# The turn of k placed behind the turn of q in the bank of the weighted values, and the heads multiplied in the middle of VectorE's step

### Which function is being tuned?

```python
x  = x + layernorm(attention(layernorm(x)))     # softmax(8 * qn @ kn.T + slope*bias, causal) @ v, then @ Wout
xd = quantise(layernorm(x)); wd = quantise(weight)   # nearest value of a 6-bit grid, scale = max|block| / 7.5
x  = x + layernorm(xd @ wd.T + bias)
```

### Which lines change?

The turned k goes into ps_heads instead of a bank of ps_work. TensorE turns it directly behind q, ahead of the projection, and weighs the values only when k's low part has been taken from the bank. ScalarE takes k's high part ahead of the squares, VectorE k's low part ahead of their reduction. VectorE multiplies the heads of pair u-1 in step u, between two pieces of the layer norm or the quantising (in step 6 behind the last piece and ahead of the copy of xd's turn), where it multiplied those of pair u-2 at the start of step u.

```diff
--- before
+++ after
@@ USES_PRO, bank_uses: k's turn leaves bank 2 of ps_work @@
-        if u + 2 < PAIRS or not last:
-            c += [("kT", u + 2)]
@@ ScalarE @@
             def high_k(c, v):
-                n, bank = c.w("kT", v)
-                act.wait_ge(work_filled[bank], n + 1)
-                act.activation(k_hi[:, v % PAIRS, NNULL:NNULL + N], ps_work[:, bank, :], ACT.Copy).then_inc(k_high, 1)
+                act.wait_ge(k_turned, c.pair(v) + 1)
+                act.activation(k_hi[:, v % PAIRS, NNULL:NNULL + N], ps_heads[:], ACT.Copy).then_inc(k_high, 1)
...
                     if c.ahead(u + 1):
                         high_q(c, u + 1)
+                    if c.ahead(u + 2):
+                        high_k(c, u + 2)
                     if c.ahead(group_of(u)[1]):
                         squares(c, u)
                     exps(c, u, 0)
-                    if c.ahead(u + 2):
-                        high_k(c, u + 2)
@@ TensorE @@
-                transposes(use_work(c, what, v), lambda t: src[:, t, col:col + 128], filled(c, what, v))
+                if what == "qT":
+                    transposes(use_work(c, what, v), lambda t: src[:, t, col:col + 128], work_filled[TURN])
+                else:
+                    transposes(ps_heads, lambda t: src[:, t, col:col + 128], k_turned)
+
+            def heads_free(c, v):
+
+                if isinstance(c, Prologue) and v == PAIRS:
+                    pe.wait_ge(null_ready, 2)
+                elif isinstance(c, Prologue) or c.first and v < 4:
+                    pe.wait_ge(k_split, c.pair(v))
+                else:
+                    pe.wait_ge(headed, c.pair(v - 3))
@@ weigh @@
                 if c.behind(u - 1):
                     pe.wait_ge(headed, k)
+                if c.ahead(u + 3):
+                    pe.wait_ge(k_split, k + 4)
@@ body of TensorE @@
                     if c.ahead(u + 1):
                         turn(c, "qT", u + 1)
+                    if c.ahead(u + 2):
+                        heads_free(c, u + 2)
+                        turn(c, "kT", u + 2)
                     if c.ahead(group_of(u)[1]):
                         if u == 6:
                             x_turned(c)
                         project(c, u)
                     scores(c, u, 0)
                     scores(c, u, 1)
-                    if c.ahead(u + 2):
-                        turn(c, "kT", u + 2)
                     if c.behind(u - 1):
                         weigh(c, u - 1)
@@ VectorE: split_k reads ps_heads; prep_xln, finish_x1 and start_xd are each cut in two @@
-                src = fetch(c, "kT", v)
+                dve.wait_ge(k_turned, c.pair(v) + 1)
                 dve.wait_ge(k_high, c.pair(v) + 1)
-                dve.tensor_tensor(k_lo[:, u, mid], src, k_hi[:, u, mid], ALU.subtract).then_inc(evacuated(c, "kT", v), 1)
+                dve.tensor_tensor(k_lo[:, u, mid], ps_heads[:], k_hi[:, u, mid], ALU.subtract).then_inc(k_split, 1)
@@ body of VectorE @@
                 for u in STEPS:
-                    if c.behind(u - 2):
-                        finish_heads(c, u - 2)
                     if c.ahead(u + 1):
                         split_q(c, u + 1)
-                    if c.ahead(group_of(u)[1]):
-                        reduce_squares(c, u)
                     if c.ahead(u + 2):
                         split_k(c, u + 2)
                     if c.ahead(group_of(u)[1]):
+                        reduce_squares(c, u)
                         normalise(c, u)
...
                         if u == 2:
-                            finish_x1(c.b - 1)
+                            scale_y(c.b - 1)
                         if u == 3:
-                            start_xd(c.b - 1)
-                    elif u == 3:
-                        quantise_scale(wf_sb[:], 128)
-                    width = 128 if c.first else N
+                            scale_x1(c.b - 1)
                     if u == 4:
                         quantise_step(width)
                     if u == 5:
                         quantise_round(width)
-                        quantise_ties(width)
                     if u == 6:
                         quantise_end(width, wd_ready if c.first else xd_ready)
+                    if c.behind(u - 1) and u != 1:
+                        finish_heads(c, u - 1)
+                    if u == 1 and not c.last:
+                        prep_xln_stats(c.b + 1)
+                    if u == 2 and not c.first:
+                        finish_x1(c.b - 1)
+                    if u == 3:
+                        if c.first:
+                            quantise_scale(wf_sb[:], 128)
+                        else:
+                            start_xd(c.b - 1)
+                    if u == 5:
+                        quantise_ties(width)
                     evacuate(c, c.place(MIDDLE, u))
+                    if u == 1:
+                        if not c.first:
+                            fetch(c, "y", 1)
+                        finish_heads(c, 0)
                     evacuate(c, c.place(LATE, u))
                     evacuate(c, c.place(END, u))
```

More of the change, by code:

```diff
@@ L117, in bank_uses @@
     return [a, b, c]
-USES_PRO = [[("xT", 1), ("tok", 5), ("kT", PAIRS + 1)],
+USES_PRO = [[("xT", 1), ("tok", 5)],
             [("xT", 0)],
-            [("kT", PAIRS), ("qT", PAIRS)]]
+            [("qT", PAIRS)]]
 USES_TAIL = [[], [("xd", 0), ("f", 0)], [("sum", PAIRS - 1)]]
@@ L311, in layer @@
         q_high, k_high = sem("q_high"), sem("k_high")
+        k_turned, k_split = sem("k_turned"), sem("k_split")
         rows_set = sem("rows_set")
@@ L899, in prologue @@
                           start=True, stop=True).then_inc(null_summed, 1)
+                heads_free(c, PAIRS)
                 turn(c, "kT", PAIRS)
+                heads_free(c, PAIRS + 1)
                 turn(c, "kT", PAIRS + 1)
@@ L1082, in prep_xln, with prep_xln_stats @@
                 standardise(xln, x_in, mv, rstd).then_inc(normed, 1)
+            def prep_xln_stats(b):
                 dve.wait_ge(normed, b * 2 + 1)
@@ L1127, in normalise @@
                     src = ps_work[:, 0:2, :]
-                if u == 7 or not isinstance(c, Prologue):
-                    n, bank = c.w(what + "T", PAIRS + 1 if early else v - 1)
-                    dve.wait_ge(work_filled[bank], n + 1)
+                if what == "q" and not early:
+                    dve.wait_ge(work_filled[TURN], c.n("qT", v - 1) + 1)
+                if what == "k" and (u == 7 or not isinstance(c, Prologue)):
+                    dve.wait_ge(k_turned, c.pair(v))
                 dst = qn if what == "q" else kn
@@ L1224, in finish_y, with scale_y, finish_x1 @@
                     layer_stats(lambda t: y_sb[:, t, :], fstats, fmv, fvar, fvar_ready)
-            def finish_x1(b, y=y_sb):
+            def scale_y(b, y=y_sb):
                 dve.wait_ge(frstd_ready, b * 3 + 1)
                 stepped(standardise(tmp, y, fmv, frstd))
+            def finish_x1(b):
                 dve.wait_ge(x1_loaded, b * 16 + 16)
@@ L1234, in finish_x1, with scale_x1, start_xd @@
                 layer_stats(lambda t: x1[:, t, :], fstats, fmv, fvar, fvar_ready)
-            def start_xd(b):
+            def scale_x1(b):
                 dve.wait_ge(frstd_ready, b * 3 + 2)
                 stepped(standardise(u_sb, x1, fmv, frstd))
+            def start_xd(b):
                 settle()
@@ L1283, in prologue @@
                 prep_xln(0)
+                prep_xln_stats(0)
                 prep_xn(0)
@@ L1329, in body @@
                     if c.ahead(group_of(u)[1]):
+                        reduce_squares(c, u)
                         normalise(c, u)
+                    width = 128 if c.first else N
                     if not c.last:
@@ L1363, in tail @@
             def tail(c):
-                finish_heads(c, PAIRS - 2)
                 finish_heads(c, PAIRS - 1)
@@ L1368, in tail @@
                 layer_stats(lambda t: y[:, t, :], fstats, fmv, fvar, fvar_ready)
-                finish_x1(B - 1, y)
+                scale_y(B - 1, y)
+                finish_x1(B - 1)
+                scale_x1(B - 1)
                 start_xd(B - 1)
```

### What did one profiled run look like?

One profiled execution on the slowest core, in us unless ns is written; L12 is line 12 of the kernel. 1 busy time (PEld: TensorE's weight loads), 2 busy tenths in 40 slices (PEclk: granted clock), 3 DMA queues, 4 the chain that ended last, 5 costly groups with the idle time before them and its releaser, 6 DMA issues.

```text
span 818.9 us, 19990 instructions
## 1 busy us (share of the span) xinstructions
PE 738.1 (90%) x6547; PEld 542.6 (66%) x6547; DVE 554.6 (68%) x1075; ACT 467.6 (57%) x806; POOL 450.2 (55%) x1174
## 2 busy tenths in 40 slices
PE   4699999998999989999999989999899999999851
PEld 3467767766686667866677666866677666776641
DVE  5754756777658776768667776577757786467636
ACT  4456755565646657467555656466664675556410
POOL 4146754556635665457655566456654576556820
PEclk9889999999999999999999999999999999999985
DMA  8300000000100001000000001000010000000000
GB/s 174 65 14 2 1 2 1 2 2 2 40 0 0 0 0 39 0 0 0 18 22 0 0 0 39 0 0 0 0 39 0 0 0 15 13 2 1 1 27 13
DMA packets 16069, 11.04 MB, mean 13 GB/s; under 512 B 1470, under 2 KB 15294, under 8 KB 15924
## 3 DMA queue, kind: packets, MB, share of 16 engines
q1 hardware_dynamic: 15366, 8.66, 4.2%
q0 software_dynamic: 640, 1.69, 1.2%
HBM read 8.26 MB, written 2.10 MB: 13 GB/s over the span
## 4 chain that ended last, share of the span: by engine, by line
PE 65%; DVE 19%; issue 6%; ACT 5%; POOL 2%; SPq 1%; DMA 1%; DVEq 0%; ACTq 0%; POOLq 0%
PE ps_scores L809 18%; PE ps_heads L824 10%; PE ps_work L847 8%; PE ps_work L862 7%; PE ps_work L755 6%; PE ps_work L757 4%; PE ps_work L756 4%; PE ps_work L836 3%; DVE qn L1132 2%; DVE tmp L1072 2%; ACT k_hi L615 2%; PE ps_work L834 1%; ACT r_s L600 1%; PE ps_work L884 1%; ACT v_sb L644 1%
## 5 line engine op out<-in xcount | busy, mean ns | idle before, releaser
L481 POOL TENSOR_SCALAR_AFFINE_SELECT probs<-probs 128x128 f32<-128x128 f32 (+1 forms) x512 | 131.2, 294 | 282.4 <-ACT probs L577 279.2
L577 ACT ACTIVATE probs<-ps_scores 128x1024 f32<-128x1024 f32 (+2 forms) x192 | 170.0, 886 | 82.1 <-PE ps_scores L809 81.5
L505 POOL TENSOR_TENSOR added<-added,probs 128x258 f32<-128x258 f32 (+2 forms) x384 | 165.0, 436 | 20.1
L824 PE MATMUL ps_heads<-probs,v_sb 128*64 128x512 f32 (+4 forms) x1280 | 156.9, 389 | 2.4 <-POOL probs L481 2.4
L824 PEld LDWEIGHTS ps_heads<-probs,v_sb 128*64 128x64 f32 x1280 | 82.0, 136 | 82.8 <-issue 69.9
L495 POOL TENSOR_TENSOR added<-probs 128x386 f32<-128x386 f32 x128 | 117.1, 936 | 0.0
L1115 DVE TENSOR_REDUCE ss<-sq 128x16 f32<-128x1024 f32 x64 | 77.9, 1217 | 45.2 <-ACT sq L589 45.2
L600 ACT ACTIVATE r_s<-ps_work 128x512 f32<-128x512 f32 x64 | 38.3, 599 | 122.8 <-PE ps_work L836 122.7
L809 PE MATMUL ps_scores<-q_hi,k_hi 64*128 64x512 f32 (+4 forms) x640 | 105.1, 324 | 0.0
L809 PE MATMUL ps_scores<-q_hi,k_lo 64*128 64x512 f32 (+4 forms) x640 | 94.0, 289 | 0.0
L809 PE MATMUL ps_scores<-q_lo,k_hi 64*128 64x512 f32 (+4 forms) x640 | 93.9, 289 | 0.0
(11 more groups left out here) (142 smaller groups left out, 1455.1 us busy)
## 6 DMA issues: line engine op xcount, KB each, us to landing
x_in<-in_L_attn_x_dram SPq DMA_DIRECT2D x8, 256.0 KB, 3.1
x<-in_L_attn_x_dram SPq DMA_DIRECT2D x8, 256.0 KB, 3.0
out_dram<-g_s SPq DMA_DIRECT2D x8, 256.0 KB, 2.4
heads<-in_L_attn_Wkv_dram SPq DMA_DIRECT2D x2, 512.0 KB, 5.8
k_rows<-in_krows_dram POOLq DMA_DIRECT2D x2, 493.9 KB, 13.3
heads<-in_L_attn_Wq_dram SPq DMA_DIRECT2D x1, 512.0 KB, 8.2
wout_sb<-in_L_attn_Wout_dram SPq DMA_DIRECT2D x1, 512.0 KB, 7.6
k_rows<-in_krows_dram POOLq DMA_DIRECT2D x2, 164.6 KB, 8.4
```

The costliest lines, as they stand in the source:

```text
L481: last = pool.affine_select(out=tk, in_=tk, compare_op=ALU.is_ge, fill=0.0, base=0, pattern=[[1, width]], channel_multiplier=-1)
L505: pool.tensor_tensor(a[:, at:], a[:, at:], p[:, PCOL[kt]:PCOL[kt] + QN[kt]], ALU.add) \
L577: act.activation(probs_sb[v % 2][:, :, p0:p0 + CW[j]], ps_scores[:, k % 4:k % 4 + 2, 0:CW[j]], ACT.Exp) \
L824: mm = pe.matmul(ps_heads[HALF[half], Q0[kt]:], v_sb[:, kt, h0:h0 + DH], probs[u % 2][half][:, PCOL[kt]:PCOL[kt] + QN[kt]], start=(kt == 0 ...
```

### How fast was the old version?

| what | value |
|---|---|
| median of 3 runs (lowest, highest) | 820.86 us (819.15, 820.98) |
| the profiled execution, its span | 820.54 us, 818.9 us |
| granted clock of TensorE, mean | 0.97 |
| busy: TensorE, VectorE | 738.1 us (90%), 554.6 us (68%) |
| busy: ScalarE, GpSimd | 467.6 us (57%), 450.2 us (55%) |
| the chain that ended last: TensorE, VectorE, issue, ScalarE | 65%, 19%, 6%, 5% |

### What was predicted before the run?

It took TensorE as the bound, in a few steps VectorE, whose layer norm and quantisation TensorE awaits. 2.8 less 1.0 is 1.8 us a batch, 12.6 us over seven; on 820.9 us this gives 833.5 us, within 825 to 840 us.

### Faster or slower?

Run time went up by 4.3%.

The changed kernel takes 855.54 us, median of 4 runs (851.37 to 859.92), against 820.0 us before, median of 4 as well. The ratio is 1.043, with a 95% interval of 1.039 to 1.047: 35.5 us slower. The profiled execution took 851.37 us, with a span of 849.7 us.

The account below looks back on a forecast made before the run.

Parts of the forecast that it names:

- 2.8 us lost: Step 6: heads 5 ahead of the copy of xd's turn start the linear layer 2.8 us later, in each of seven batches.
- 1.0 us gained: Net gain by the time g_y is ready, 1.0 us a batch out of the 3.8 us of three TensorE waits.
- the turn fills old waits: k's turn, about 0.6 us, now ahead of the projection, fills part of the waits for v_sb and xlnT_lo.
- what was to make up for it: k_lo computed while VectorE would wait for the squares, bringing normalising and quantising forward 0.4 to 0.8 us a step.
- The case that the prediction held against itself: Earlier quantising worth 3.8 us a batch against 2.8 lost, ending near 814 us; chance of faster 0.07.
- all three old waits for VectorE: TensorE's waits for g_y, v_sb and xlnT_lo: 1.7, 1.25 and 0.85 us a batch, 3.8 us together.

### Why was the prediction right in its direction and wrong in its size?

The prediction was 833.5 us, slower by 12.6 us, as 2.8 us lost and 1.0 us gained in each of seven batches. The measured loss is 35.5 us. Two steps failed: the half clock of TensorE, which costs some 13 us, was put at nothing without a reason, and the gain of 1.0 us a batch was a loss of 0.5 us.

**The main cause was named rightly and sized rightly.** In step 6 the multiplication of the heads of pair 5 was put ahead of the copy of the turned xd. It needs the sum of the probabilities of pair 5, which TensorE computes behind that turn, and ScalarE's two steps on it. The prediction gave 2.8 us a batch for it, and the linear layer waits 2.7 us for the copy in the changed kernel. With only the copy put back ahead of the heads the kernel took 822.3 us and not 855.5 us; with this wait alone put into the kernel before it took 848.9 us, 29.8 us more. Seven waits of 2.7 us are 19 of these 30 us.

**The clock was left out of the sum.** This is the step that failed most. With the idle time in the old order TensorE waited 1.8 us for g_y, and then worked on. Now it waits 2.0 us, works for 1.7 us, and waits 2.7 us, and in three of seven batches of the profiled execution the granted clock is 0.50 there: one linear layer took 2.07 us, not 1.16 us. With the wait for the copy alone put into the kernel before, all seven batches have such a stretch. Filling the 2.7 us with useless products, so that the copy and all that it waits for are unchanged, made the kernel 9 us faster (846.4 us, mean clock 0.975), though the filling made each linear layer start 0.8 us later, 5.5 us over seven batches. So against a clock that stays at full in every batch the lower clock costs the changed kernel about 15 us, some of which the kernel before loses too (mean clock 0.970 in its profiled execution). The runs of the same kernel give the price of the clock among themselves, where half-clock time is 2 x (1 - mean clock) x span:

| kernel | one run | another | change in half-clock time | change in time |
|---|---|---|---|---|
| before | 814.5 us at 0.979 | 823.3 us at 0.966 | 34 to 56 us | 8.8 us |
| changed | 851.4 us at 0.958 | 859.9 us at 0.947 | 71 to 91 us | 8.6 us |

That is 0.4 us of time for each us at half clock. Inside one execution of the changed kernel a batch with 13.7 us at half clock took 103.18 us and the next, with none, 98.31 us, which is 0.36. The changed kernel is at half clock for 81 us, the mean of its four runs, and the kernel before for 49 us in its profiled execution; 32 us more at 0.4 are 13 us. In the same way the kernel before with the wait alone is at half clock for 74 us and the kernel before beside it for 46 us, which gives 11 us, as much as its loss of 29.8 us exceeds its waits of 19 us.

The Trainium skill, page "TensorE: Matmul & The Clock Gate", section "HAM oscillation", takes one half of the throttled time as the penalty; these runs agree roughly and come out a little lower. Part of the half-clock time is spent waiting: in one stretch of 13.50 us at half clock TensorE was busy for 10.82 us.

**The gain of 1.0 us a batch did not come.** With the copy put back ahead of the heads, all the rest of the change together was 3 us slower than the kernel before (822.3 against 819.1 us, ratio 1.004, interval 1.001 to 1.008), and a batch at full clock took 95.54 us and not 94.99 us. Part of the expected gain was there: the waits for xlnT_lo (0.85 us a batch) and for q_lo (0.4 us) vanished. It was given back in three places:
- k's turn now stands ahead of the projection and waits for VectorE to free its bank by multiplying the heads. TensorE waits 0.45 us for that in step 5 and 1.28 us in step 6. The prediction said that the turn fills old waits, and didn't ask whether the bank is free by then. These 1.7 us a batch are not all lost, as TensorE's busy time in a batch also fell, from 90.2 to 89.5 us.
- The waits for v_sb and g_y grew, from 1.25 to 1.6 us and from 1.7 to 2.0 us. The heads lie in VectorE's chain to both, and what was to make up for it didn't come. The prediction took k_lo, the low part of k, to be computed while VectorE would wait for the squares. But over the run VectorE waits about as long for the squares as before (46.4 us, and 45.2 us before), while moving k_lo ahead took work out of the time in which VectorE waits for r_tok, the factor of the normalising. That time now stands empty: VectorE waits 41 us for it over the run, where it waited 1 us. The timeline of VectorE in step 6 of the changed kernel shows it:

```profile
495.66 0.75 DVE L1168 SCALAR_TENSOR_TENSOR q_lo<-ps_work,qk_scale,q_hi 128x512 fp32r<-128x512 f32 x1 [0.20 <-DVE g_s L1217]
496.33 0.68 DVE L1161 TENSOR_TENSOR k_lo<-ps_heads,k_hi 128x512 fp32r<-128x512 f32 x1
497.36 1.22 DVE L1132 TENSOR_REDUCE ss<-sq 128x16 f32<-128x1024 f32 x1 [0.35 <-ACT sq L588]
499.26 1.22 DVE L1150 SCALAR_TENSOR_TENSOR qn<-r_tok,ps_work 128x1024 f32<-128x1024 f32 x1 [0.69 <-ACT r_tok L594]
```

From q_lo to the end of the quantising this takes 6.70 us (495.66 to 502.36), where the same instructions in the kernel before take 5.47 us (481.19 to 486.66), with a single wait of 0.33 us among them. In this step the kernel before didn't wait for the squares at all.
- The last operation on g_y took 1.24 us and not 0.69 us (see the last section).

**The sum as measured.** 19 us from the wait for the copy, about 13 us from the clock, 3 us from the rest: 35 us, against 35.5 us measured. The first is read from the waits and the third is measured by moving one thing; the 13 us are an estimate, from the half-clock time of the runs and the slope of 0.4. The case that the prediction held against itself was that an earlier start of the quantising is worth all three old waits for VectorE, 3.8 us a batch; of this nothing showed.

**What stays open.** With k's turn undone and the heads left in the middle the kernel took 858.4 us; its interval overlaps that of the changed kernel. So the 3 us of the rest are not divided between k's turn and the place of the heads. That the wait for the copy brings more half-clock time is shown, but not which idle time sets it off in a single batch: in one batch of the changed kernel the clock was at half before this wait began, 0.4 us behind the end of the wait for g_y, while in another it stayed at full through both waits. A kernel with the sums of step 6 ahead of the turn of xd wasn't tried.

### What carries over to other kernels?

Before an instruction is put ahead of another in an engine's fixed order, ask for each stage separately when its inputs come: the multiplication of the heads, with all the rest of the change, cost 3 us in the other seven steps, and in the one step where the copy stands behind it it cost 33 us. When a turn or copy moves into another bank, add the wait for that bank to the sum, also where it fills an old gap. And where TensorE's idle time grows, price the clock along with it: here a wait of 2.7 us, seven times, cost 19 us as a wait and some 11 to 13 us more in the work around it.

### What did the runs show of the hardware that was not expected?

**Added work that makes the kernel faster.** Four useless products in TensorE's wait took the time from 855.5 to 846.4 us, through the granted clock (mean 0.953 to 0.975). Sixteen added transposes in the same place did not: the changed kernel with them took 872.0 us at a mean clock of 0.947 to 0.961, of which 15 us are the pause of the next paragraph.

**A pause at the head of the loop.** With 16 added transposes in the body of the loop (32 instructions with their weight loads) TensorE paused for 2.7 to 3.3 us in each of five passes, where the next pass begins; with the four products (16 instructions by the trace), or none, it did not. The pause coincides with the longer instruction list, and the shorter filling was without it; that instruction loading is its cause was not shown. The Trainium skill, page "Runtime: NRT & Kernel Launch", section "Instruction fetch mechanics", states that a taken branch to a place outside the window of loaded pages forces a fetch before execution goes on, which fits these rows.

**The same operation of VectorE at two lengths.** The last multiplication of g_y (128x512 f32 on SBUF) took 1.24 us in the changed kernel, where GpSimd's addition had begun before it, and 0.69 us in the kernel before, where it began at 485.97 and GpSimd's addition at 486.06. Over the run its nine instances have a median of 1.24 us after the change and of 0.69 us before. The rows of the changed kernel, both engines:

```profile
500.48 2.61 POOL L494 TENSOR_TENSOR added<-probs 128x386 f32<-128x386 f32 x2
501.12 1.24 DVE L1226 TENSOR_TENSOR g_y<-g_y,scl 128x512 f32<-128x512 f32 x1
```

With the copy put back the same operation again took 1.24 us beside an addition of 2.60 us. Whether the overlap is the cause was not tested.
